# Reordering the head of a convolution and FFN kernel: parameters shared with Pool, scale rows under the convolution

**Profile.** One profiled execution on the slowest core, in us unless ns is written; L12 is line 12 of the kernel. 1 busy time (PEld: TensorE's weight loads), 2 busy tenths in 40 slices (PEclk: granted clock), 3 DMA queues, 4 the chain that ended last, 5 costly groups with the idle time before them and its releaser, 6 DMA issues.

```text
span 1184.3 us, 15015 instructions
## 1 busy us (share of the span) xinstructions
PE 1155.2 (98%) x5562; PEld 952.6 (80%) x5562; DVE 891.4 (75%) x964; ACT 848.6 (72%) x1396; POOL 221.0 (19%) x136
## 2 busy tenths in 40 slices
PE   5899999999999999999999999999999999999996
PEld 4899998788788878878878878888888888888883
DVE  6698854777777777777777898887777777777775
ACT  6533212888788788788878797778788788788773
POOL 0022000211332332121121241211211211211213
PEclk9899999999999999999999999999999999999999
DMA  8587868531464366434443775555434434444514
GB/s 296 159 267 247 286 200 266 145 81 54 116 162 114 108 163 158 130 100 107 107 107 95 239 206 153 163 177 143 107 103 111 107 103 111 107 101 113 151 48 166
DMA packets 66975, 173.94 MB, mean 147 GB/s; under 512 B 11654, under 2 KB 17222, under 8 KB 66902
## 3 DMA queue, kind: packets, MB, share of 16 engines
q1 hardware_dynamic: 66870, 172.95, 50.8%
q0 software_dynamic: 32, 0.03, 0.0%
HBM read 159.94 MB, written 15.83 MB: 148 GB/s over the span
## 4 chain that ended last, share of the span: by engine, by line
PE 92%; SPq 3%; DVE 2%; DMA 1%; issue 1%; POOL 0%; ACT 0%; DVEq 0%; POOLq 0%
PE pair L1211 27%; PE pair L1232 26%; PE pair L1252 26%; PE pair L1166 10%; DMA toep<-kernel_padded 1%; SPq L352 1%; DMA kernel_padded<-k_sb 0%; PE pair L1146 0%; POOL o L591 0%; DVE arg L746 0%; DVE y_nat L881 0%; PE pair L1281 0%; PE pair L1314 0%; SPq L377 0%; DVE turns L841 0%
## 5 line engine op out<-in xcount | busy, mean ns | idle before, releaser
L985 DVE SCALAR_TENSOR_TENSOR acc<-pair,s_down,acc 128x1024 f32<-128x1024 f32 x328 | 420.5, 1283 | 197.8 <-PE pair L1252 197.4
L667 ACT ACTIVATE pair<-pair,ratio 128x512 f32<-128x512 f32 x616 | 381.7, 665 | 100.5 <-PE pair L1211 100.2
L686 ACT ACTIVATE pair<-pair,ratio 128x512 f32<-128x512 f32 x581 | 360.2, 659 | 122.0 <-PE pair L1232 121.9
L1211 PE MATMUL pair<-high,wg 128*128 128x512 f32 x704 | 278.8, 396 | 0.0
L1211 PE MATMUL pair<-low,wg 128*128 128x512 f32 x704 | 276.5, 393 | 0.0
L1232 PE MATMUL pair<-high,wu 128*128 128x512 f32 x672 | 267.7, 398 | 0.4 <-DVE sil L963 0.4
L1252 PE MATMUL pair<-mid_h,wd 128*128 128x512 f32 x688 | 267.7, 391 | 0.0
L1252 PE MATMUL pair<-mid_l,wd 128*128 128x512 f32 x672 | 264.7, 394 | 0.0
L1232 PE MATMUL pair<-low,wu 128*128 128x512 f32 x672 | 263.2, 392 | 0.0
L543 POOL CAST mid_h<-sil 128x1024 fp32r<-128x1024 f32 (+1 forms) x43 | 45.1, 1049 | 695.7 <-DVE sil L963 685.0
L1211 PEld LDWEIGHTS pair<-high,wg 128*128 128x128 f32 x704 | 132.1, 188 | 31.7 <-ACT pair L667 1.1
(11 more groups left out here) (157 smaller groups left out, 598.8 us busy)
## 6 DMA issues: line engine op xcount, KB each, us to landing
q_in<-rows_backwards SPq DMA_DIRECT2D x86, 512.0 KB, 4.6
z_in<-zeros_plus_one SPq DMA_DIRECT2D x130, 256.0 KB, 4.7
toep<-kernel_padded SPq DMA_DIRECT2D x64, 512.0 KB, 6.7
q_in<-_L_ffn_down_qweight_dram SPq DMA_DIRECT2D x42, 512.0 KB, 4.8
u_all<-in_x_dram SPq DMA_DIRECT2D x16, 512.0 KB, 10.0
x_fin<-in_x_dram SPq DMA_DIRECT2D x12, 512.0 KB, 8.3
out_dram<-x_fin SPq DMA_DIRECT2D x12, 512.0 KB, 5.3
high_parts<-staged SPq DMA_DIRECT2D x8, 512.0 KB, 3.0
```

What stands on the lines that cost most here:

```text
L667: act.activation(gate_ps[:, tb, :], gate_ps[:, tb, :], ACT.Copy, scale=ratio[:, 0, G * t + g:G * t + g + 1]).then_inc(gate_scaled, 1)
L686: act.activation(up_ps(tau)[:, tb, :], up_ps(tau)[:, tb, :], ACT.Copy, scale=ratio[:, 1, G * t + g:G * t + g + 1]).then_inc(up_scaled, 1)
L985: dve.scalar_tensor_tensor(out=acc[:, hid, :], in0=ps, scalar=scale, in1=acc[:, hid, :], op0=ALU.mult, op1=ALU.add).then_inc(down_taken, 1)
L1211: mm = pe.matmul(gate_ps[:, tb, :], w["g"][tau % 2][:, g, :], rows[:, g, 512 * tb:512 * tb + 512], start=g == 0 and part == 0, stop=part = ...
```

**Timings so far.**

| what | value |
|---|---|
| time, median of 3 runs | 1187.47 us (1185.72 to 1187.68) |
| the profiled execution: its time, its span | 1186.11 us, 1184.3 us |
| TensorE busy, over the span | 1155.2 us (98%) |
| TensorE busy in 0 to 20 us, in 20 to 40 us | 10.49 us, 12.24 us |
| granted TensorE clock in 20 to 40, 40 to 60, 60 to 80 us | 0.74, 0.92, 1.00 |
| share of the DMA engines in 20 to 40, 40 to 60, 60 to 80 us | 0.74, 0.54, 0.81 |
| first matmul of the FFN | 198.70 us |

**Reference program.**

```python
dtA = (-exp(log_A_real) + 1j * A_imag) * exp(log_dt)[:, None]      # 64 channels, 64 states
Cs = (C[..., 0] + 1j * C[..., 1]) * (exp(dtA) - 1.0) / A           # A = dtA / dt
kernel = 2.0 * einsum('hn,hnl->hl', Cs, exp(dtA[:, :, None] * arange(L))).real
u_m = x * mask[:, None, :]                                         # positions before the row's length
y = (causal convolution of u_m with kernel, by channel) + u_m * D[:, None]
y = y * mask[:, None, :]
gate, up = y2 @ Wg, y2 @ Wu                                        # W = (q - (z + 1)) * scale, groups of 128
out = ((gate * sigmoid(gate) * up) @ Wd).astype(float16)
return x + out
```

**Modification.** The parameters: Pool computes the norm, the series for exp(x) - 1 near zero, the products with C and the copies of `are` and `aim` into `par_h`; VectorE keeps the angles and the last products. ScalarE's queue issues five loads of the head, `log_dt`, the identity and the first three x rows. The transposes of x use four PSUM banks in place of two while the convolution hasn't begun, and twelve groups, not thirteen, are turned ahead of it. The exponentials of chunks 0 and 1 are one instruction, and chunks 0 to 2 have places of their own in the tiles. The second chunk is multiplied ahead of the convolution. The loads of shifts, scales and zeros move from SyncE's queue ahead of the first store to a place between the Toeplitz loads of the third and the fourth group. The core of the diff:

```diff
+def place_of(c):
+    return (0, 4, 8)[c] if c < 3 else 8 * ((c + 1) % 2), CHUNKS[c][1]
...
-        turn_ps = bank[0:2]
+        turn_ps = bank[0:2] + bank[4:6]
+        def turned_in(g, k):
+            return turn_ps[(2 * g + k) % 4 if g < HEAD_TURNS else k]
...
         @block.sync
         def _(sp):
-            sp.dma_start(logs[:, 0:1], log_dt.rearrange("(h o) -> h o", o=1)).then_inc(logs_in, 16)
             sp.dma_start(logs[:, 1:1 + NS], log_A).then_inc(logs_in, 16)
             sp.dma_start(ai_in[:], A_imag).then_inc(ai_loaded, 16)
+            sp.dma_start(c_in[:], C).then_inc(c_loaded, 16)
             sp.dma_start(tab[:], ctab).then_inc(tab_in, 16)
-            sp.dma_start(x_in(0), x_rows(0)).then_inc(x_loaded[0], 16)
-            sp.dma_start(ident[:], ident_in).then_inc(ident_in_sb, 16)
-            sp.dma_start(x_in(1), x_rows(1)).then_inc(x_loaded[1], 16)
-            sp.dma_start(c_in[:], C).then_inc(c_loaded, 16)
-            sp.dma_start(x_in(2), x_rows(2)).then_inc(x_loaded[2], 16)
+            for g in range(3, 6):
+                sp.dma_start(x_in(g), x_rows(g)).then_inc(x_loaded[g], 16)
...
-            for g in range(3, NG):
+            for g in range(6, HEAD_TURNS):
                 sp.dma_start(x_in(g), x_rows(g)).then_inc(x_loaded[g], 16)
...
-            sp.dma_start(shifts[:], stab).then_inc(shifts_in, 16)
-            load_rows()
             store_kernels(0)
             load_toeplitz(0)
+            for g in range(HEAD_TURNS, HEAD_TURNS + 2):
+                sp.dma_start(x_in(g), x_rows(g)).then_inc(x_loaded[g], 16)
             store_kernels(1)
             load_toeplitz(1)
+            for g in range(HEAD_TURNS + 2, NG):
+                sp.dma_start(x_in(g), x_rows(g)).then_inc(x_loaded[g], 16)
...
             for g in range(NG - 2):
                 if g == 0:
                     store_kernels(2)
+                if g == 1:
+                    sp.dma_start(shifts[:], stab).then_inc(shifts_in, 16)
+                    load_rows()
...
         @block.gpsimd
+            do(both(norm[:], ai_in[:], ai_in[:], ALU.mult), both(w_re[:], ci, ai_in[:], ALU.mult),
+               both(w_im[:], cr, ai_in[:], ALU.mult))
+            pool.wait_ge(are_ready, 1)
...
+            both(norm[:], norm[:], v1, ALU.add).then_inc(norm_ready, 1)
+            for c in (1 / 120.0, 1 / 24.0, 1 / 6.0, 0.5, 1.0):
+                do(both(near[:], near[:], near_0[:], ALU.mult))
+                do(pool.tensor_scalar(near[:], near[:], c, None, ALU.add))
+            do(both(near[:], near[:], near_0[:], ALU.mult))
+            do(pool.tensor_scalar(near_0[:], are[:], -0.25, None, ALU.is_ge))
+            pool.wait_ge(first_done, 1)
...
+            both(em1[:], near[:], far, ALU.add).then_inc(em_ready, 1)
...
+            pool.wait_ge(inv_ready, 1)
+            both(w_re[:], w_re[:], inv[:], ALU.mult).then_inc(w_ready, 1)
+            both(w_im[:], w_im[:], inv[:], ALU.mult).then_inc(w_ready, 1)
+            pool.wait_ge(aim_ready, 1)
+            for n in range(2):
+                pool.tensor_copy(par_h[:, 0, n, :], are[:]).then_inc(par_ready, 1)
+                pool.tensor_copy(par_h[:, 1, n, :], aim[:]).then_inc(par_ready, 1)
...
         @block.scalar
         def _(act):
+            act.dma_start(logs[:, 0:1], log_dt.rearrange("(h o) -> h o", o=1)).then_inc(logs_in, 16)
+            act.dma_start(ident[:], ident_in).then_inc(ident_in_sb, 16)
+            for g in range(3):
+                act.dma_start(x_in(g), x_rows(g)).then_inc(x_loaded[g], 16)
...
+            take_rows(0, 4)
+            sizes(1, 0, 8)
+            act.activation(warm[:], ident[:, 0:1], ACT.Sin)
+            take_turned(4, 0)
+            angles(0)
+            take_turned(4, 1)
+            take_rows(5, 10)
+            angles(1)
+            take_rows(10, HEAD_TURNS)
+            sizes(2, *place_of(2))
+            angles(2)
...
         @block.vector
-            arguments(0)
-            combine(0)
+            exp_sizes(0, 0, 8)
+            turn_angles(0)
+            reduce_angles(0)
             dve.wait_ge(lens_in, 16)
             do(dve.tensor_copy(lens[:], lens_i[:]))
+            combine(0)
+            turn_angles(1)
+            dve.wait_ge(d_loaded, 16)
+            take_kernel(0)
+            reduce_angles(1)
...
         @block.tensor
-            for g in range(6):
+            for g in range(3):
                 turn(g)
             pe.wait_ge(par_ready, 8)
...
-            for g in range(6, 10):
+            for g in range(3, 7):
                 turn(g)
...
             multiply_kernel(0)
-            for g in range(10, 13):
+            for g in range(7, HEAD_TURNS):
                 turn(g)
+            multiply_kernel(1)
             for hc in range(NG // 4):
                 for q in range(4):
                     convolve(hc, q)
-                    if 4 * hc + q < 3:
-                        turn(13 + q)
+                    if HEAD_TURNS + 4 * hc + q < NG:
+                        turn(HEAD_TURNS + 4 * hc + q)
```

More of the change, by code:

```diff
@@ L23 @@
 NG = H // HG
-HC = 8
+HEAD_TURNS = 12
 CHUNKS = ((0, 4), (4, 4), (8, 8), (16, 8), (24, 8), (32, 8), (40, 8), (48, 8), (56, 8))
@@ L211, in build_program @@
                 dt, eA = exps[:, 0:1], exps[:, 1:1 + NS]
-                (are, are_arg, aim, exp_are, half_aim, arg_s, arg_c, sn, cs, em1, t1, t2, t3, zr, zi, inv) = (
-                    sbe(n, [H, NS]) for n in ("are", "are_arg", "aim", "exp_are", "half_aim", "arg_s", "arg_c", "sn",
-                                              "cs", "em1", "t1", "t2", "t3", "zr", "zi", "inv"))
+                (are, aim, exp_are, half_aim, arg_s, arg_c, sn, cs, t1, t2, t3, zr, p1, p2, p3, p4, inv) = (
+                    sbe(n, [H, NS]) for n in ("are", "aim", "exp_are", "half_aim", "arg_s", "arg_c", "sn", "cs", "t1",
+                                              "t2", "t3", "zr", "p1", "p2", "p3", "p4", "inv"))
+                norm, em1, near, near_0, w_re, w_im = (
+                    sbe(n, [H, NS]) for n in ("norm", "em1", "near", "near_0", "w_re", "w_im"))
+                far, v1, v2 = rest[:, 0:NS], power[:, 0:NS], logs[:, 0:NS]
             y_nat = sbo("y_nat", [P, 2, KT, P])
@@ L256, in build_program @@
         dve_step = sem("dve_step")
-        f_args, f_done = sem("f_args"), sem("f_done")
+        pool_step = sem("pool_step")
+        are_ready, aim_ready, first_args, first_done = sem("are_ready"), sem("aim_ready"), sem("first_args"), sem("first_done")
+        norm_ready, inv_ready, w_ready, em_ready = sem("norm_ready"), sem("inv_ready"), sem("w_ready"), sem("em_ready")
+        sizes_ready, sizes_done = sem("sizes_ready"), sem("sizes_done")
+        angles_ready, angles_done = sem("angles_ready"), sem("angles_done")
         par_ready, par_turned = sem("par_ready"), sem("par_turned")
@@ L528, in _, with do, both @@
             pool.dma_start(kpad[:, L:KPAD], zero[:]).then_inc(zero_stored, 16)
+            step = Count(pool_step)
+            def do(*steps):
+                for ins in steps:
+                    step.inc(ins)
+                pool.wait_ge(pool_step, step.value())
+            def both(out_, a_, b_, op):
+                return pool.tensor_tensor(out_, a_, b_, op)
+            pool.wait_ge(ai_loaded, 16)
+            pool.wait_ge(c_loaded, 16)
+            cr, ci = c_in[:, :, 0], c_in[:, :, 1]
+            do(both(norm[:], ai_in[:], ai_in[:], ALU.mult), both(w_re[:], ci, ai_in[:], ALU.mult),
+               both(w_im[:], cr, ai_in[:], ALU.mult))
+            pool.wait_ge(are_ready, 1)
+            do(pool.tensor_scalar(near_0[:], are[:], -0.25, 0.25, ALU.max, ALU.min),
+               both(v1, eA, eA, ALU.mult))
+            do(pool.tensor_scalar(near[:], near_0[:], 1 / 5040.0, 1 / 720.0, ALU.mult, ALU.add),
+               both(v2, cr, eA, ALU.mult))
+            both(norm[:], norm[:], v1, ALU.add).then_inc(norm_ready, 1)
[5 more added lines that the diff above has]
+            pool.wait_ge(first_done, 1)
+            do(both(near[:], near[:], near_0[:], ALU.mult),
+               pool.tensor_scalar(far, exp_are[:], 1.0, None, ALU.subtract),
+               pool.tensor_scalar(near_0[:], near_0[:], -1.0, 1.0, ALU.mult, ALU.add))
+            do(both(far, far, near_0[:], ALU.mult))
+            both(em1[:], near[:], far, ALU.add).then_inc(em_ready, 1)
+            do(both(v1, ci, eA, ALU.mult), both(w_re[:], w_re[:], v2, ALU.subtract))
+            do(both(w_im[:], w_im[:], v1, ALU.add))
+            pool.wait_ge(inv_ready, 1)
[5 more added lines that the diff above has]
+                pool.tensor_copy(par_h[:, 1, n, :], aim[:]).then_inc(par_ready, 1)
             for g in range(HALF_G):
@@ L594, in _ @@
         def _(act):
-            act.wait_ge(ident_in_sb, 16)
[L596 to L649, removed]
+            act.dma_start(logs[:, 0:1], log_dt.rearrange("(h o) -> h o", o=1)).then_inc(logs_in, 16)
@@ new lines, in _, with sizes, angles @@
```

(175 more changed lines are left out.)

**Estimate beforehand.** It took one chain (first channels' kernel computed, stored, reloaded) to bound the head, then SyncE's queue the convolution and TensorE the rest. Some 3 us for a later fourth group and about 1 us for the clock gave +4: 1191 us, range 1184 to 1196.

**Effect.** The kernel now needs 0.81% more time.

The changed kernel takes 1196.32 us (median of 4 runs, 1194.33 to 1197.04) against 1186.6 us in the same comparison, a ratio of 1.0081 (95% interval 1.0062 to 1.0100): 9.7 us slower. The profiled execution has a span of 1194.6 us.

A forecast was written before the change was run, and what follows sets the result against it.

The forecast's parts named there:

- the loads hold up the fourth group: SyncE's queue: moved loads take 12 to 13 us, fourth group's rows go out at 70, TensorE idles nearly 10 us.
- the third group's store and the Toeplitz rows behind it come some 7 us earlier: SyncE's queue: with the convolution beginning near 31 instead of 37.79, the third chunk's kernel is stored some 7 us earlier.
- Why the head gave so little: Before the convolution: savings of 1.75 us (queue), 1.28 us (table load) and an estimated 2 to 5 us more.
- The clock: TensorE after the idle time: the clock may be low again, about 1 us more in the mean.
- the rest of the program just moves: After the convolution: the rest, bound by TensorE, only shifts, by +4 us.
- the later start of the fourth group: Convolution: TensorE starts the fourth group some 3 us later than before, so the head's gain is spent.

**Why the prediction was right in direction and wrong in size.**

The main cause of the loss is the move of the scale and zero loads in SyncE's program order, to a place between the Toeplitz loads of the third and fourth channel group. With these loads put back alone the kernel took 1186.73 us instead of 1196.32, a ratio of 1.0008 to the kernel before; with the move alone in the kernel before, it took 1192.48 us against 1185.69. SyncE's queue issues its transfers one after another, and TensorE had to wait for the rows of the fourth group, which stood behind these loads.

- That the loads hold up the fourth group: right. The 17 issues took the queue 10.17 us, against the 12.5 reckoned; the fourth group's rows went out at 73.79 us instead of 64.49, and TensorE, which came to that group at 70.75, stood idle for 7.36 us, where nearly 10 were expected. That it is issuing, and not traffic, was shown by issuing the same loads from Pool's queue in the same stage: 1188.06 us, ratio 1.0011 (0.9992 to 1.0029). In the head, where they lay before, the changed kernel's queue has nothing to do from 10.1 to 29.66 us.
- That the third group's store and the Toeplitz rows behind it come some 7 us earlier: this step failed. The prediction subtracted a store of the third chunk's kernel 7 us earlier and 12.5 us of issues from one another and got a fourth group some 5.5 us late in the queue. Measured, the store went out at 51.48 instead of 54.97, 3.5 us earlier, and the Toeplitz load behind it only 0.95 us earlier. The fourth group's rows were therefore 9.3 us late. Two errors to the other side hid part of this: the issues took 2.3 us less than reckoned, and the first row landed 4.27 us after its issue, where the prediction took 6 us, about the median of all rows.
- Why the head gave so little: of the saving of 1.75 us in the queue, 1.28 us for a table load and an estimated 2 to 5 us more, only the first came (the first store went out 1.63 us earlier). Pool's part wasn't free. Its chain of small dependent steps delivered exp(x) - 1 at 15.75 us, VectorE waited 4.61 us for it, and the parameters were complete at 18.87 instead of 17.74. ScalarE's table loads were not hidden: they came after the turned x that it waited for, and the sine started at 25.96 instead of 25.14. The convolution began at 36.91, not near 31; it waited at the end for the second chunk's multiplication, which now stands ahead of it. With the move of the loads alone in the kernel before it began at 34.71, so the rest of the change made the head 2.2 us longer. Which of its parts did so is read from the trace; no run took them apart.
- Why even the 3.5 us didn't reach the queue: the change also put x rows, 1 MB, into the same queue ahead of the second and the third store, and the queue waits until a store has landed. That took 5.18 and 4.05 us instead of about 1.5. The prediction didn't price it. With these x rows put back alone the kernel took 1193.45 us (ratio 1.0062); with both moves undone, 1183.62 us (0.9982).
- The clock: reckoned at 1 us in the mean. The 64 matmuls of the group after the wait took 12.25 us instead of 9.25, with a granted clock of 0.50 for the first 5.9 us, and 9.38 at 1.00 when TensorE turned an unread tile during the wait. But that kernel took 1194.95 us, 1.4 less, which its interval doesn't separate from zero. So the group lost 3.0 us, three times what was reckoned; how much of that reaches the end stays open.
- That the rest of the program just moves: right to within 0.8 us, from the FFN's first matmul at 208.16 us on. Left out of the sum was one more x group turned under the convolution, 0.91 us.

So the predicted 1191 us fell short of 1196.32 by 5.3 us. The sum had 3 us for the later start of the fourth group, measured were 5.52; 1 us for the clock, measured 3.00 in that group; nothing for the turned group, measured 0.91.

What is left when both moves are undone is a small gain of 0.18%. By the trace most of it lies in the clock, which no run took apart: the convolution begins hardly earlier (37.02 against 37.79 us), but its first 64 matmuls take 9.38 us, at a granted clock of 1.00 from the first on, while in the kernel before the first 16 alone took 4.69, at 0.50. TensorE turned five groups of x ahead of it and was then idle for 1.21 us, where it had been idle for 3.31 us before.

On the queues, the Trainium skill (page "Trainium Kernel Development and Optimization", section Key Constraints) says that transfers of the SP, ACT and POOL queues run on the same 16 DMA engines, and that issuing from several "only saves the sequencer's issue time". The run with Pool's queue agrees: here that saving is nearly the whole loss, a ratio of 1.0011 instead of 1.0081. The page "DMA: Bandwidth & Descriptors" of the Trainium skill (section Issuing engines are not separate DMA queues) calls this time usually small relative to the transfer. For a single load the trace agrees: the shift table's issue held the queue for 0.45 us, and the load landed 2.5 us after it began. But the queue issues one at a time, and 17 in a row, 0.6 us each, made 10.17 us.

**What to carry to other kernels.**

Ask of a moved load which queue issues it and whether that queue has spare time there, not whether the engines do: the same loads cost 9 us in a stage where SyncE's issues run back to back, and nothing that could be measured from Pool's queue in that stage, or in the changed kernel's head, where SyncE's queue had idle time for them. A queue that waits for a store to land can also wait for large loads that it issued just ahead of the store; whether these would have held it up less from another queue, no run shows. An earlier start is worth what the next wait lets through, so follow it to the link that ends last before it is put into a sum.

**What the runs showed of the hardware.**

- What an issue cost its queue didn't follow the bytes: 0.47 us for a load of 0.2 KB of zeros, 0.61 us for 32 KB of scales, 0.43 us for 512 KB of Toeplitz rows. The 17 moved loads held SyncE's queue for 0.37 to 0.82 us each; in the head of the kernel before, shortly behind 13 x rows, one of them held it for 2.50 us.
- A store of 16 or 32 KB took 1.5 us to land with little ahead of it in its queue, and 4.05 to 6.65 us behind 1 MB of x rows issued 4 to 6 us before. Later stores, behind copies of packed weights, took 2.7 to 5.4 us.
- After 7.36 us idle, 64 matmuls took 12.25 us, with a granted clock of 0.50 for the first 5.9 us and 1.00 behind them; after transposes that nobody read, and 0.97 us idle, they took 9.38 us at 1.00.
- Pool's steps on 64x64 elements took 0.31 us (product of two tensors) and 0.37 us (one tensor with constants), and followed one another in the dependent chain at 0.40 to 0.47 us; VectorE's took about 0.2 us, one after another at about 0.25. While Pool worked, seven of VectorE's took 0.34 to 0.36 us; that Pool is the cause no run shows.
